# A two-layer decoder with attention and expert stages: scores from fp32r parts on two row halves of the array, and weights that arrive turned

## The diff under test

The score parts become two fp32r parts each (leading and remaining), stacked to three pairs of 16 rows, with a 49th row that holds the softmax shift against a row of ones, so that the exponential has no bias. Each stack is loaded twice, at partition rows 0 and 64; key tiles of even number multiply on the lower row half of the array and those of odd number on the upper. The parts in DRAM are fp32. The first head's rows come in four pieces. VectorE's split of q and k is one instruction for each block instead of three, and ScalarE squares what GpSimd squared. Ten weight arrays are handed over turned, so that the transposes of weights go, in the projections and in every expert; the routed weights are split straight from SBUF. The shared expert's weights are loaded and split inside the output projection. `x` is not kept through attention but loaded again behind it. Routed tokens are gathered two experts ahead.

```diff
-Q_PARTS = [0, 1, 2, 0, 1, 0]
-K_PARTS = [0, 0, 0, 1, 1, 2]
+Q_PARTS = [0, 1, 0]
+K_PARTS = [0, 0, 1]
 SROWS = len(Q_PARTS) * D
-MROWS = SROWS + 3
+MROWS = SROWS + 2
+HALVES = (0, 64)
+STACKED = HALVES[1] + MROWS
...
-def project_qkv(nc, k, x, x_in, loads, wt, qparts, kparts, vall, norms):
+
+def project_qkv(nc, k, x, x_in, loads, wt, wt_dram, qparts, kparts, vall, norms):
...
-        part = [pool.sb(f"part{s}", [P, 2 * CH, GW], BF16) for s in range(3)]
-        rest = pool.sb("rest", [P, GW])
+        part = [pool.sb(f"part{s}", [P, 2 * CH, GW], F32R) for s in range(2)]
...
+                sp.dma_start(wt[:, :, :], wt_dram.rearrange("(c p) f -> p c f", p=P)).then_inc(wt_in, 16)
...
-                    pool_eng.wait_ge(high_ok, NB * g + NB)
-                    pool_eng.wait_ge(psN_ok, g)
-                    nc.gpsimd.tensor_tensor(squares[:, :, :], part[0][:, :, :], part[0][:, :, :], ALU.mult).then_inc(square_ok, 1)
...
+                    dve.wait_ge(stored, g * STORES)
                     for b in range(NB):
                         dve.wait_ge(high_ok, NB * g + b + 1)
-                        nc.vector.scalar_tensor_tensor(rest[:, :], psQ[b][:, :], D ** -0.5 if b < CH else 1.0, part[0][:, b, :],
-                                                       ALU.mult, ALU.subtract).then_inc(psQ_free, 1)
-                        dve.wait_ge(psQ_free, NB + NB * g + b + 1)
-                        nc.vector.tensor_copy(part[1][:, b, :], rest[:, :]).then_inc(mid_ok, 1)
-                        dve.wait_ge(mid_ok, NB * g + b + 1)
-                        nc.vector.tensor_tensor(part[2][:, b, :], rest[:, :], part[1][:, b, :], ALU.subtract).then_inc(low_ok, 1)
-                        dve.wait_ge(low_ok, NB * g + b + 1)
+                        nc.vector.scalar_tensor_tensor(part[1][:, b, :], psQ[b][:, :], D ** -0.5 if b < CH else 1.0,
+                                                       part[0][:, b, :].bitcast(F32), ALU.mult, ALU.subtract).then_inc(psQ_free, 1)
...
+                        scale = D ** -0.5 if b < CH else 1.0
+                        nc.scalar.activation(squares[:, b, :], psQ[b][:, :], ACT.Square, scale=scale).then_inc(square_ok, 1)
+                        nc.scalar.mul(part[0][:, b, :], psQ[b][:, :], scale).then_inc(high_ok, 1)
...
-        qs = [pool.sb(f"qs{s}", [MROWS, T], BF16) for s in range(NSTK)]
-        ks = [pool.sb(f"ks{s}", [MROWS, T], BF16) for s in range(NSTK)]
+        qs = [pool.sb(f"qs{s}", [STACKED, T], F32R) for s in range(NSTK)]
+        ks = [pool.sb(f"ks{s}", [STACKED, T], F32R) for s in range(NSTK)]
+        one_row = pool.sb("one_row", [2, GW])
+        shift_row = pool.sb("shift_row", [1, GW], F32R)
...
-                    nc.scalar.activation(dst, flat(scores[u % 2])[:, 0:dst.shape[1]], ACT.Exp, bias=bound[:, 0:1]).then_inc(p_ok, 1)
+                    nc.scalar.activation(dst, flat(scores[u % 2])[:, 0:dst.shape[1]], ACT.Exp).then_inc(p_ok, 1)
...
-                if u == 0:
-                    pe.wait_ge(stack_in[j % NSTK], STACK * (i + 1 + j // NSTK))
+                if u == 0 and h:
+                    pe.wait_ge(stack_in[j % NSTK], STACK * (i + 1 + j // NSTK) - (0 if j % NSTK else ROWS))
+                if h == 0 and u == 0:
+                    pe.wait_ge(early_in, 3 * ROWS)
+                if h == 0 and u == KEYS_AT:
+                    pe.wait_ge(keys_in, ROWS)
+                if h == 0 and u == ROWS_AT:
+                    pe.wait_ge(stack_in[0], ROWS)
...
-                    ins = t.matmul(flat(scores[u % 2])[:, at:at + GW - q0], ks[j % NSTK][0:SROWS, kt * P:(kt + 1) * P],
-                                   qs[j % NSTK][0:SROWS, qb * GW + q0:(qb + 1) * GW], start=True, stop=True)
+                    half = HALVES[kt % 2]
+                    ins = t.matmul(flat(scores[u % 2])[:, at:at + GW - q0],
+                                   ks[j % NSTK][half:half + SROWS + 1, kt * P:(kt + 1) * P],
+                                   qs[j % NSTK][half:half + SROWS + 1, qb * GW + q0:(qb + 1) * GW], start=True, stop=True,
+                                   tile_position=(half, 0))
...
+            sp.wait_ge(row_ok, 1)
+            for s in range(NSTK):
+                for half in HALVES:
+                    row = qs[s][half + SROWS:half + SROWS + 1, :].rearrange("o (g t) -> o g t", t=GW)
+                    sp.dma_start(row.bitcast(F32), shift_row[:, :].bitcast(F32).unsqueeze(1).to_broadcast([1, G, GW])).then_inc(rows_in, 16)
...
+            load_rows(sp, qs, qparts, Q_PARTS, h, s, 0, T, stack_in[s])
+            load_rows(sp, ks, kparts, K_PARTS, h, s, 0, T, stack_in[s])
+
+        def load_rows(sp, dst, parts, order, h, s, t0, t1, sem):
+
+            for half in HALVES:
                 for n, part in enumerate(order):
-                    sp.dma_start(dst[s][n * D:(n + 1) * D, :],
-                                 parts[part, bass.ds(h * D, D), :]).then_inc(stack_in[s], 16)
+                    sp.dma_start(dst[s][half + n * D:half + (n + 1) * D, t0:t1].bitcast(F32),
+                                 parts[part, h * D:(h + 1) * D, t0:t1]).then_inc(sem, 16)
...
+                late, some = T - GW, 2 * GW
+                load_rows(sp, qs, qparts, Q_PARTS, 0, 0, late, T, early_in)
+                load_rows(sp, ks, kparts, K_PARTS, 0, 0, 0, some, early_in)
+                load_rows(sp, ks, kparts, K_PARTS, 0, 0, late, T, early_in)
+                sp.wait_ge(clear, CLEARED)
+                for s in range(NSTK):
+                    for half in HALVES:
+                        rows = ks[s][half + SROWS:half + MROWS, :].rearrange("o (g t) -> o g t", t=GW)
+                        sp.dma_start(rows.bitcast(F32), one_row[:, :].unsqueeze(1).to_broadcast([2, G, GW])).then_inc(ones_in, 16)
+                load_rows(sp, ks, kparts, K_PARTS, 0, 0, some, late, keys_in)
+                load_rows(sp, qs, qparts, Q_PARTS, 0, 0, 0, late, stack_in[0])
...
+                v.tensor_scalar(shift_row[:, :].rearrange("o (g t) -> o g t", t=P),
+                                k["ones"][0:1, :].unsqueeze(1).to_broadcast([1, GT, P]), root[:, :], -SLACK,
+                                ALU.mult, ALU.mult).then_inc(row_ok, 1)
...
-def attention_out(nc, k, x, o, wo, gate_dram, hrows, hT_all, logits):
+def attention_out(nc, k, x, x_loads, o, wo, wo_dram, gate_dram, hrows, hT_all, logits, shared):
...
+                sp.dma_start(wo[:, :, :], wo_dram.rearrange("(c p) f -> p c f", p=P)).then_inc(wo_in, 16)
+                sp.dma_start(gateT[:, :, :], gate_dram.rearrange("(c p) e -> p c e", p=P)).then_inc(gate_in, 16)
+                for to, rows, sem in x_loads:
+                    sp.dma_start(to, rows).then_inc(sem, 16)
+                for n, (w, _) in enumerate(shared):
+                    sp.dma_start(raws[n][:, :].rearrange("p (n c) -> p n c", c=w.shape[1]),
+                                 w.rearrange("(n p) c -> p n c", p=P)).then_inc(raw_in, 16)
...
+                    dve.wait_ge(x_loads[g][2], 16)
...
+                for n, (_, split) in enumerate(shared):
+                    dve.wait_ge(raw_lead, n + 1)
+                    nc.vector.tensor_tensor(split[:, 1, :, :].rearrange("p a c -> p (a c)"), raws[n][:, :],
+                                            split[:, 0, :, :].rearrange("p a c -> p (a c)"), ALU.subtract).then_inc(raw_rest, 1)
+                dve.wait_ge(raw_rest, len(shared))
...
+                for n, (_, split) in enumerate(shared):
+                    nc.scalar.copy(split[:, 0, :, :].rearrange("p a c -> p (a c)"), raws[n][:, :]).then_inc(raw_lead, 1)
...
-        FILLS = 8
-
-        def target(n, u, part):
-
-            if n < 4:
-                return (wg, wu)[n // 2][u][:, part, n % 2, :]
-            if n < 6:
-                return wd[u][:, part, 2 * (n - 4):2 * (n - 4) + 2, :].rearrange("p a c -> p (a c)")
-            return tokT[u][:, part, n - 6, :]
-
-        def sources(n, u):
-
-            if n < 4:
-                return [raw[u][n // 2][:, r, (n % 2) * P:(n % 2 + 1) * P] for r in range(FT)]
-            if n < 6:
-                return [raw[u][2][:, r, c * P:(c + 1) * P] for c in (2 * (n - 4), 2 * (n - 4) + 1) for r in range(CH)]
-            return [rows[u][:, j, (n - 6) * P:(n - 5) * P] for j in range(J0)]
+        FILLS, PIECES = CH, 3
+        split = [(wg[u], wu[u], wd[u]) for u in range(2)]
+        flat = lambda b: b.rearrange("p a c -> p (a c)")
...
                 def body(e, i, u, last):
-                    if not last:
-                        pool_eng.wait_ge(psT_ok, FILLS * e)
+                    if not (isinstance(e, int) and e + 2 >= E0):
+                        pool_eng.wait_ge(psT_ok, FILLS * e + FILLS)
                         pool_eng.wait_ge(share_ok, e + 1)
-                        gather(e + 1, 1 - u)
+                        gather(e + 2, u)
...
+                    if not last:
+                        take_share(e + 1, i + u, 1 - u)
...
+                def weights(e, i, n, u):
```

(93 more changed lines are left out.)

206 lines of the change are left out of this document (70 added, 136 removed).

## The computation

```python
x = x + causal_softmax_attention(layernorm(x))   # 16 heads of 16 channels, T = 4096
x = x + experts(layernorm(x))                    # 16 experts, each takes its top 512 tokens, F = 512, plus a shared expert
x = x + linear_attention(layernorm(x))           # cumulative k/v state, 16 heads
x = x + two_of_eight_moe(layernorm(x))           # top-2 of 8 experts, capacity 640, F = 1024

# the first step, cut to its core
qkv = einsum('bte,fe->btf', h, in_proj_weight)
q = q / sqrt(16)
scores = where(causal, einsum('bhqd,bhkd->bhqk', q, k), -inf)
out = einsum('bhqk,bhkd->bhqd', softmax(scores), v)
out = einsum('bte,fe->btf', out, out_proj_weight)

# the second, for each expert (exact gelu)
g, u = einsum('becd,efd->becf', x_tok, Wg), einsum('becd,efd->becf', x_tok, Wu)
eo = einsum('becf,edf->becd', gelu(g) * u, Wd) * topk_w[..., None]
```

## Baseline

| | |
|---|---|
| time, median of 3 runs | 2906.9 us (2905.84 to 2908.66) |
| the profiled execution | 2905.99 us, span 2904.3 us, mean granted clock 0.937 |
| busy over the span | PE 2536.7 us (87%), ACT 1601.0 (55%), PEld 1389.4 (48%), DVE 1281.9 (44%), POOL 638.5 (22%) |
| input projection, to 158 us | DVE 75 to 85% busy, PE 70 to 90%; waits from 20 to 160 us: ACT `qkv_part` for the store of the group before 31.7 us (7 times), PE for POOL `qkv_squares` 25.6 us |
| attention, scores from 172.8 to 1357.8 us | from 200 to 600 us PE is busy 394.97 of 400 us, ACT 358.38, granted clock 1.00 |
| routed experts, in 1750 to 2210 us | PE 376.47 of 460 us, ACT 156.67, DVE 210.97, granted clock 0.89 |
| PE waits at the borders | `wout` weights 7.0 us, `wsh` weights 5.9 us, ahead of the `wlin` transposes 15.6 us |

### Its profile

How to read it: one execution, slowest core, us unless ns; L and a number is a source line. 1 busy time by engine, 2 the same in 40 slices (tenths; PEclk the granted TensorE clock), 3 DMA queues, 4 the chain that set the end, 5 groups by cost and what they waited for, 6 DMA issues and landing times. The chain is left out here.

```text
span 2904.3 us, 38663 instructions
## 1 busy us (share of the span) xinstructions
PE 2536.7 (87%) x15528; PEld 1389.4 (48%) x15528; DVE 1281.9 (44%) x2634; ACT 1601.0 (55%) x1808; POOL 638.5 (22%) x551
## 2 busy tenths in 40 slices
PE   7769999999999999998878678898849899857998
PEld 4412222222222222222767557787735555536998
DVE  7712222222222222222556644444447877664654
ACT  2258888888888888886332123333312222213554
POOL 2200000000000000000023434443424444433443
PEclk9979999999999999999889889998979999978999
DMA  4231111111111111100110114444320000032442
GB/s 134 87 66 23 23 23 22 23 22 23 23 22 23 23 23 23 23 1 6 59 43 27 51 62 101 110 107 103 80 71 15 15 30 16 30 97 67 115 104 48
DMA packets 111771, 142.44 MB, mean 49 GB/s; under 512 B 18192, under 2 KB 98656, under 8 KB 108512
## 3 DMA queue, kind: packets, MB, share of 16 engines
q1 hardware_dynamic: 91616, 111.92, 15.5%
q0 software_dynamic: 19968, 27.96, 5.8%
HBM read 94.60 MB, written 44.99 MB: 48 GB/s over the span
## 5 line engine op out<-in xcount | busy, mean ns | idle before, releaser
L624 ACT ACTIVATE att_ring<-att_scores,att_bound 128x1536 f32<-128x1536 f32 x608 | 904.4, 1517 | 73.3 <-PE att_scores L689 69.3
L689 PE MATMUL att_scores<-att_qs,att_ks 96*128 96x512 bf16 (+3 forms) x2304 | 579.5, 366 | 13.6 <-DMA att_ks<-kparts_dram 12.5
L711 PE MATMUL att_psO<-att_ring,att_vs 128*32 128x512 f32 x3584 | 478.2, 606 | 0.0
L689 PEld LDWEIGHTS att_scores<-att_qs,att_ks 96*128 96x128 bf16 x2304 | 175.1, 98 | 602.6 <-ACT att_ring L624 254.7
L648 DVE COPY att_osb<-att_psO 128x512 f32<-128x512 f32 x128 | 88.5, 692 | 512.6 <-PE att_psO L711 512.6
L764 POOL COPY att_vs<-values_vall 128x544 f32<-128x544 f32 x16 | 10.7, 666 | 1045.5 <-PE att_psO L711 1044.7
L624 ACT ACTIVATE att_diag<-att_scores,att_bound 128x1280 f32<-128x1280 f32 x128 | 167.7, 1323 | 64.9 <-PE att_scores L689 63.2
L655 DVE TENSOR_REDUCE att_sums<-att_psO 128x68 f32<-128x272 f32 x128 | 56.2, 439 | 328.0 <-PE att_psO L718 327.5
L711 PEld LDWEIGHTS att_psO<-att_ring,att_vs 128*32 128x32 f32 x3584 | 70.7, 108 | 166.7 <-issue 113.7
L711 PE MATMUL att_psO<-att_diag,att_vs 128*32 128x128 f32 (+3 forms) x1024 | 144.5, 446 | 0.2 <-DVE att_diag L639 0.2
L1866 POOL DMA_INDIRECT acc_dram<-rt_y,rt_to x64 | 101.1, 1580 | 177.3 <-DVE rt_y L1928 150.9
(11 more groups left out here) (385 smaller groups left out, 3796.0 us busy)
## 6 DMA issues: line engine op xcount, KB each, us to landing
experts_w<-L_ffn_w SPq DMA_DIRECT2D x16, 1024.0 KB, 7.1
att_qs<-qparts_dram SPq DMA_DIRECT2D x96, 128.0 KB, 4.8
att_ks<-kparts_dram SPq DMA_DIRECT2D x96, 128.0 KB, 7.7
first_o<-L_ffn_Wg SPq DMA_DIRECT2D x16, 512.0 KB, 4.3
first_o<-L_ffn_Wu SPq DMA_DIRECT2D x16, 512.0 KB, 5.3
first_o<-L_ffn_Wd SPq DMA_DIRECT2D x16, 512.0 KB, 6.2
qparts_dram<-qkv_part SPq DMA_DIRECT2D x24, 256.0 KB, 2.8
kparts_dram<-qkv_part SPq DMA_DIRECT2D x24, 256.0 KB, 3.0
```

Source lines behind the costliest of these rows:

```text
L624: nc.scalar.activation(dst, flat(scores[u % 2])[:, 0:dst.shape[1]], ACT.Exp, bias=bound[:, 0:1]).then_inc(p_ok, 1)
L689: ins = t.matmul(flat(scores[u % 2])[:, at:at + GW - q0], ks[j % NSTK][0:SROWS, kt * P:(kt + 1) * P], qs[j % NSTK][0:SROWS, qb * GW + q0:( ...
L711: ins = t.matmul(psO[n % 2][32 * c:32 * c + 32, GW - p.shape[1]:], vs[j % 2][:, GT * kg + c, :], p, start=m in STARTS and (qb > 0 or c == ...
```

## Forecast, written ahead of the run

TensorE was taken to pace attention, the largest stage, with ScalarE limiting its gain. Attention 90, routed experts 80, projection 18, borders and attention's start 30, less 5 for reloading x, sum to 213 us: 2694 us, range 2640 to 2790.

## On the chip

Faster: a run takes 6.3% less time than it did.

The changed kernel takes 2723.6 us (2719.5 to 2724.4) against 2907.6 us, a ratio of 0.9365 with a 95% interval of 0.9349 to 0.9381: 184 us less. Its profiled execution spans 2717.5 us against 2904.3.

| stretch | before, us | after, us | difference |
|---|---|---|---|
| start to the last squared lengths of the input projection | 147.2 | 107.6 | -39.6 |
| from there to the first score matmul | 25.6 | 46.0 | +20.4 |
| first to last score matmul | 1184.4 | 1141.5 | -42.9 |
| last score to the shared expert's first matmul | 118.1 | 101.7 | -16.4 |
| from there to the first routed gate matmul | 246.9 | 252.1 | +5.2 |

A forecast was written before the change was run, and what follows sets the result against it.

The forecast's parts named there:

- The step on routed experts: Routed experts: weight transposes, the wait for gathered rows and slow transposes save 6 us an expert, 95 in all, taken as 80.
- The discount for a falling clock: Routed experts: 80 us taken instead of 95, since the clock may fall as the stage gets denser.
- The step on attention: Attention: fp32r score tiles overlapping on opposite row halves save 150 us of TensorE; ScalarE caps this at 113, 90 taken.
- The second half: Attention scores: neighbouring tiles on opposite row halves overlap, so three take about two columns' times, some 0.2 us less each step.
- The first half: Attention scores: fp32r costs no more for each column than bf16, priced from 0.27 us a matmul in a routed expert.
- The claim that ScalarE would stop attention's gain first, at 113 us,: Attention: ScalarE's exponentials are busy for 1072 us of 1185, so at most about 113 us can go.
- The input projection and the start of attention: Projection gains 18 us from less VectorE work and no wait on GpSimd; attention's start gains 7 us.
- The larger stores: Input projection: stores grow from 1.5 to 2 MB a group and stay single-buffered, weighed within the 18 us gain.
- The borders: Between stages: 7 + 6 + about 10 us of transposes and waits go; the reload of x costs 5.
- The strongest rival: Attention: fp32r with 49 rows neither overlaps nor keeps rate; 480 us more, near 3260 us; slower in any way had 0.09.
- The milder one: Attention: only the overlap fails, attention stays as it is, kernel near 2785 us; no chance of its own given.

## Afterwards

### Why the direction and the range held, and which terms were off

**The main cause of the measured 184 us** is the routed experts: 107.9 us of the 186.8 between the two traces. In the kernel before, a ring through GpSimd set their pace: scatter the outputs of an expert, gather the rows of the next, turn them, multiply down, scatter again, 25.4 us an expert. Gathering two experts ahead takes the gathers out of that ring. With it alone in the kernel before, the stage fell from 394.8 to 323.1 us and the kernel from 2905.9 to 2833.7 us. From then on TensorE is the limit (PE busy for 322 of 328 us), and the transposes that the turned weights save count in full: another 36 us, to 286.9. With gathers one ahead put back into the changed kernel, so that the turned weights are all that is new in the stage, it took 430.1 us, 35 more than before, and the kernel 2862.1 us. So the two parts don't add up: the turned weights lose in this stage by themselves and gain only behind the deeper gather.

**The step on routed experts (80 us forecast, 107.9 measured)** had the right direction and missed the mechanism. It added the weight transposes (2.4 us an expert) to the wait for rows (3.1 us) as two costs of TensorE, and took 15 us off for a clock that might fall. While the ring set the pace, less work for TensorE could only lengthen the wait: with turned weights and gathers one ahead it waited 118 us for rows in the stage, and 45.5 in the kernel before. The sum came near by luck, because the change held both parts. The discount for a falling clock had the wrong sign. The granted clock of the stage rose from 0.92 to 0.99 as TensorE lost its waits, and fell to 0.85 where they grew. In the kernel before TensorE was idle for 3.1 to 4.4 us ahead of 14 of the sixteen sets of row transposes. Eleven of these sets took 1.91 to 1.97 us, against 1.03 us now, and the down products behind them 6.8 to 7.9 us, against 6.0. The other three, behind waits of 3.1 to 3.2 us as well, took 1.09 or 1.10 us, and their down products 6.0. The Trainium skill has this effect in "TensorE: Matmul & The Clock Gate", Part 1: after idle time the array runs at 1.2 GHz, half of its full clock. The trace agrees in eleven of the 14 cases.

**The step on attention (90 us forecast, 42.9 measured)** was the term that was mis-sized most. It said that fp32r costs no more for each column than bf16 and that overlapping tiles save about 0.2 us of each group of three. The second half held: with all tiles on one row half a group took 0.89 us, with two halves 0.66, so the overlap is worth 0.23 us. The Trainium skill's "TensorEngine Tiling (Array Packing)", Key Properties, states that different tiles can load weights and multiply in parallel. The trace agrees, with two starts 3 ns apart. The first half failed: without the overlap the fp32r group cost 0.14 us more than bf16's 0.75. The time went to the switch from value products to scores: the second score starts 0.336 us after the first, not 0.226, while the weight load takes 183 ns instead of 98. That the first load lies open there is read off these starts and was not tried by itself, and fp32r, 49 rows and the row half came together. The load's time goes with the type: with 128 rows, too, an fp32r load takes 188 ns. The Trainium skill's "TensorE: Matmul & The Clock Gate", on Fast Weight Load, says that this faster path is on only for inputs that are not fp32 and measured at about twice the speed. The trace agrees, if fp32r counts as fp32 there: 98 ns against 183. The mistake was to take fp32r's price from a stretch of six matmuls in a row (0.27 us each) for groups of three between other work. In such a stretch the starts lie 0.227 us apart although each load takes 188 ns, so the loads hardly show. Nor did the stretch run at a lower clock, as the forecast took it: the granted clock was 1.00 there. The dearer switch also takes 0.15 us back at the output transposes (from their start to the next score 0.59 us instead of 0.44). Net, a step fell by 0.09 us and not 0.2. Summed by distances of starts over attention, scores took 526.0 us before and 470.9 after, values 582.7 and 581.8, and transposes 75.8 and 88.9.

**The claim that ScalarE would stop attention's gain first, at 113 us,** was not put to the test, since TensorE's own gain ended sooner. TensorE still sets the pace at 1.65 us a step with ScalarE's work at 1.45. ScalarE's floor moved as well, by 90 ns an exponential, since the exponential lost its bias operand. With a bias operand put back the kernel took 2732.3 us, 9 more, so this side effect is worth 0.3 to 0.4%.

**The input projection and the start of attention (18 and 7 us gained, by the forecast; 39.6 gained and 20.4 lost)** erred in both directions. In the projection TensorE's wait for GpSimd's squares (25.6 us in eight groups) is gone, past the first group also the one for VectorE (4.1 us), and the turn of the weights ahead of it as well. The larger stores cost less than the smaller ones had, for ScalarE waited 11.2 us for them and 31.7 before. PE is busy for 97 of the first 110 us. At the start of attention the forecast overlooked a new dependency. The 49th row must be in place before any score, and its four DMAs of 16 KB stand in the queue behind the first head's keys and queries. TensorE waited 36.9 us for them. With those four issued first the wait was 17.9 us and the kernel took 2704.7 us, 19 less by the medians and 11 by the traces: half of the wait was the order of the queue.

**The borders** were forecast at 23 us less 5 for the reload of `x`, and gave 16.4 behind attention and 5.6 in the rest, with 5.2 lost in the shared expert's stretch. 4.5 of those are a later start on the first expert's rows. From the shared expert's last gate matmul to the first row transposes it takes 23.8 us and not 19.3, and TensorE is idle for 14.7 us of them, where it had turned weights before. The next expert's weights are now issued in the midst of these first gathers, the last of which lands after 5.6 us and not 2.7. With the gathers two ahead alone the stretch stayed at 19.4 us.

The strongest rival, that fp32r with 49 rows neither overlaps nor streams at full rate, with about 3260 us, did not come about. The milder one, that there is no overlap and attention stays as it is, with 2785 us, was too mild: with one row half the kernel took 2931.1 us. Some 60 us of that, by estimate, are a clock that stayed low at attention's start, so without them it would be near 2870 us. In sum, the terms erred by -47 (attention), +28 (routed experts), +22 (projection) and -27 us (start of attention), and these largely cancelled, which is luck: 2694 us was forecast, 2723.6 measured.

### What to carry to other kernels

Before pricing work that goes from one engine, follow the ring that sets a stage's period through all engines and queues. If the engine waits in that ring, removing its work buys idle time and a lower clock, until the ring itself is cut, here by prefetching one stage deeper. Price a matmul type in the pattern in which it will run: the fp32r group of three between other work cost 0.14 us more than bf16's, which a long run of the same matmuls did not show. A row or a constant that now gates the first matmul belongs at the head of the DMA queue.

### What the runs showed of the hardware that was not expected

- A bias operand of one column cost ScalarE 90 ns an exponential of 128x1536 (1520 against 1430 ns), also where the column was all zeros. The Trainium skill's "ScalarE: Activation LUTs", What ACT_TABLE_LOAD costs, gives about 93 ns for each such operand. The trace agrees.
- After the same wait of 37 us, TensorE, at once busy again, got its full clock back within some 15 us with two row halves at work, and only after about 150 us with one row half of 49 rows. Why is open; only the row half of the odd key tiles differed.
- With gathers one ahead and turned weights, the 52 gathers that were under way together with a weight load landed after 5.4 us (median), the 12 others after 2.8. The last gather of each expert stands in the ring, and there it cost 1.6 us an expert.
